# Search units between halves of the last key products, weight pieces and loads in a new order

## The diff under test

Each of the two key products of the last slice is issued in its two halves (over the contraction), with one search unit behind each half: 4 units there instead of 1, so 20 units are done ahead of step 0 instead of 18, and step 0 itself issues its scores without units among them. `WORK` has a new order: the sizes of the weight rows begin at step 4 instead of 7, the last piece is at step 51 instead of 55, and the pieces `low` and `value_bias` go from steps 5 and 3 to 39 and 45. The memsets of three tiles become a piece of their own (`zeros`, step 18), and GpSimd's addition of the bias to `own` is now part of `value_bias`. On SyncE the loads of the first three weight tiles are issued between the store and the load of the last keys, and six small loads (`o_b`, `o_wT`, `fast_bT`, `v_lr`, `u_rows`, `gate`), which stood there, follow behind.

```diff
--- before.py
+++ after.py
@@ -333,12 +333,12 @@
         table.lend(("v", 7))
 
 
-        WORK = ((3, "value_bias", 0), (5, "low", 0), (7, "size", 0), (9, "size", 1), (11, "w1", 0), (12, "size", 2),
-                (13, "w1", 1), (15, "size", 3), (17, "w1", 2), (19, "size", 4), (20, "w1", 3), (21, "size", 5),
-                (23, "w1", 4), (24, "size", 6), (27, "w1", 5), (28, "size", 7), (29, "w1", 6), (31, "w1", 7),
-                (32, "u", 0), (33, "half_size", 0), (35, "half_size", 1), (39, "w2", 0), (41, "w2", 1),
-                (43, "half_size", 2), (44, "ut", 0), (45, "half_size", 3), (47, "ut", 1), (49, "scale", 0),
-                (51, "w2", 2), (55, "w2", 3))
+        WORK = ((4, "size", 0), (5, "size", 1), (7, "w1", 0), (9, "size", 2), (11, "w1", 1), (12, "size", 3),
+                (15, "w1", 2), (17, "size", 4), (18, "zeros", 0), (19, "w1", 3), (20, "size", 5), (21, "size", 6),
+                (23, "w1", 4), (25, "size", 7), (27, "w1", 5), (28, "w1", 6), (29, "w1", 7), (30, "u", 0),
+                (31, "half_size", 0), (33, "half_size", 1), (35, "ut", 0), (36, "ut", 1), (37, "w2", 0),
+                (39, "low", 0), (41, "w2", 1), (43, "half_size", 2), (44, "half_size", 3), (45, "value_bias", 0),
+                (47, "scale", 0), (49, "w2", 2), (51, "w2", 3))
 
         def weight_uses(what, n):
             return {"value_bias": [("vo",)], "low": [("low",)], "w1": [("w1", n)], "ut": [("ut", n)],
@@ -509,16 +509,17 @@
                                    stop=(k == KC - 1))
                 ins.then_inc(s_projected, 1)
 
-            def other_keys(s, t):
+            def other_keys(s, t, half=None):
                 first, end, _, _ = TILES[t]
-                i, bank = lend(("rk", s, t))
+                i, bank = lend(("rk", s, t)) if half in (None, 0) else (USE["rk", s, t][0], banks[USE["rk", s, t][0]])
                 if s == 0 and t == 0:
                     e.wait_ge(s_const_k, 16)
-                for k in range(KC):
+                for k in range(KC) if half is None else (half,):
                     convolved(s, k)
                     ins = e.matmul(bank[0:end - first, :], kw[:, k, first:end], xd[:, s, k, :], start=(k == 0),
                                    stop=(k == KC - 1))
-                ins.then_inc(s_filled[i], 1)
+                    if k == KC - 1:
+                        ins.then_inc(s_filled[i], 1)
 
             def values_of(pair):
                 i, bank = lend(("v", pair))
@@ -838,18 +839,21 @@
             values_of(6)
             done = max_scores(done, 36)
             place_max(0)
-            other_keys(3, 0)
+            for k in range(KC):
+                other_keys(3, 0, k)
+                done = max_scores(done, done + 2)
             for step, (b, j) in enumerate(STEP):
                 at, end = (2 * goal[step] if step else done), 2 * goal[step + 1]
                 for gp in range(GP):
-                    if at < end:
+                    if at < end and step:
                         score_and_search(step, gp, at)
                         at += 2
                     else:
                         score_pair(step, gp)
                     if step == 0 and gp == 0:
-                        other_keys(3, 1)
-                        at = max_scores(at, at + 2)
+                        for k in range(KC):
+                            other_keys(3, 1, k)
+                            at = max_scores(at, at + 2)
                         values_of(7)
                     if gp == GP - 1:
                         max_scores(at, end)
@@ -1182,12 +1186,14 @@
             reduce_max(14, 16)
             combine_max(0)
             split_max(0)
-            reduce_max(16, 19)
+            reduce_max(16, 20)
             lower_keys(3, 0)
-            reduce_max(19, 20)
+            reduce_max(20, 21)
             lower_keys(3, 1)
+            reduce_max(21, 22)
             for step, (b, j) in enumerate(STEP):
-                reduce_max(goal[step], goal[step + 1])
+                if step:
+                    reduce_max(goal[step], goal[step + 1])
                 if j == BLOCK_STEPS[b] - LEAD and b + 1 < NB:
                     combine_max(b + 1)
                     split_max(b + 1)
@@ -1583,12 +1589,19 @@
 
             def weights(what, n):
                 if what == "low":
-
-                    j, k = USE["low",]
-                    e.wait_ge(s_filled[j], k + 1)
+                    split_low()
+                elif what == "zeros":
+
+                    for s in range(2):
+                        e.wait_ge(s_kout[s], STORES * 16)
                     for zeros in (u_turned, *y3):
                         e.memset(zeros[:, :].bitcast(F32), 0.0).then_inc(s_low_zero, 1)
-                    split_low()
+                elif what == "value_bias":
+                    i, k = USE["vo",]
+                    e.wait_ge(s_emptied[i], k + 1)
+                    e.wait_ge(s_own_norm, TT)
+                    e.tensor_tensor(own[:, :, :], own[:, :, :], ob_all[:, :].unsqueeze(1).broadcast_to([P, TT, C]),
+                                    ALU.add).then_inc(s_biased, 1)
                 elif what == "size":
                     scales_of_fc(n)
                     ternary_of_fc(n)
@@ -1634,13 +1647,6 @@
             for step, (b, j) in enumerate(STEP):
                 if j == 2 and b > 0:
                     divide_sums(b - 1)
-                if step == BEGIN[1]:
-
-                    i, k = USE["vo",]
-                    e.wait_ge(s_emptied[i], k + 1)
-                    e.wait_ge(s_own_norm, TT)
-                    e.tensor_tensor(own[:, :, :], own[:, :, :], ob_all[:, :].unsqueeze(1).broadcast_to([P, TT, C]),
-                                    ALU.add).then_inc(s_biased, 1)
                 if step in weights_at:
                     weights(*weights_at[step])
                 if step in tail_at and tail_at[step] == "project":
@@ -1724,10 +1730,7 @@
                 e.dma_start(proj_rows, w_proj[c * P:(c + 1) * P, :]).then_inc(s_wrow[c], 16)
 
             def weights(what, n):
-                if what == "value_bias":
-                    for f in range(AHEAD):
-                        load_fc(f)
-                elif what == "w1":
+                if what == "w1":
                     load_fc(n + AHEAD)
                     if n == FT - 1:
                         load_proj(0)
@@ -1770,13 +1773,15 @@
             for s in range(NSC):
                 store_keys(s)
                 if s == NSC - 1:
-
-                    for dst, src in ((ob_all[:, :], row_of_all(o_b).broadcast_to([P, C])),
-                                     (ow[:, :, :], contraction(o_wT)), (fbT[:, :], fast_bT), (vlr[:, :], v_lr),
-                                     (u_all[:, :, :], u_rows.rearrange("p (f r) -> p f r", r=R)),
-                                     (gate_all[:, :], row_of_all(gate).broadcast_to([P, 1]))):
-                        e.dma_start(dst, src).then_inc(s_late, 16)
+                    for f in range(AHEAD):
+                        load_fc(f)
                 place_keys(s)
+
+            for dst, src in ((ob_all[:, :], row_of_all(o_b).broadcast_to([P, C])),
+                             (ow[:, :, :], contraction(o_wT)), (fbT[:, :], fast_bT), (vlr[:, :], v_lr),
+                             (u_all[:, :, :], u_rows.rearrange("p (f r) -> p f r", r=R)),
+                             (gate_all[:, :], row_of_all(gate).broadcast_to([P, 1]))):
+                e.dma_start(dst, src).then_inc(s_late, 16)
             for step, (b, j) in enumerate(STEP):
                 if j == BLOCK_STEPS[b] - LEAD + 1 and b + 1 < NB:
                     place_max(b + 1)
```

## What the kernel has to compute

```python
# attention on the layer-normed x (1, 4096, 256), 16 heads of 16
q = x @ q_w.T + q_b
xd = conv1d(x, conv_w, stride 2, padding 1, one group per channel) + conv_b    # 2048 rows
k = xd @ k_w.T + k_b;  v = xd @ v_w.T + v_b
att = softmax(q k^T / 4);  x = x + (att v) @ out_w.T + out_b
# feed-forward on the layer-normed x
ternary(w) = clip(round(w / scale), -1, 1) * scale,  scale = mean |w| of a row
h = x @ ternary(w_fc).T + gate * (x @ v.T @ fast_b.T @ u.T)
r = max(h, 0);  x = x + (r * r) @ ternary(w_proj).T
```

## Where the time went without the edit

| | before |
|---|---|
| time, median of 3 runs | 315.49 us (313.27 to 317.97) |
| profiled execution, own time | 313.49 us |
| its span (slowest core, core 6) | 312.0 us |
| spans of the 8 cores | 306.1 to 312.0 us |
| TensorE busy | 284.3 us (91%) |
| VectorE busy | 232.3 us (74%), of it the maxima 155.2 us in 128 instructions of 1,225 ns |
| ScalarE busy | 206.3 us (66%) |
| GpSimd busy | 116.9 us (37%) |
| chain that ended last, by engine | PE 58%, DVE 10%, issue 7%, DMA 6%, ACT 6%, POOL 5%, SP's queue 5% |

### Profiler output for the unedited kernel

How to read it: one execution, slowest core, us unless ns; L and a number is a source line. 1 busy time by engine, 2 the same in 40 slices (tenths; PEclk the granted TensorE clock), 3 DMA queues, 4 the chain that set the end, 5 groups by cost and what they waited for, 6 DMA issues and landing times.

```text
span 312.0 us, 7431 instructions; the slowest of 8 cores (306.1 to 312.0 us)
## 1 busy us (share of the span) xinstructions
PE 284.3 (91%) x2349; PEld 164.9 (53%) x2349; DVE 232.3 (74%) x355; ACT 206.3 (66%) x407; POOL 116.9 (37%) x152
## 2 busy tenths in 40 slices
PE   3876999999977999998999999988999999898984
PEld 3732655535454554554555554544555554556974
DVE  1789987887786557898899998887889852581455
ACT  1168796333455447998989989877988868564061
POOL 8234550300000024888585581785268600200000
PEclk9999999999998558999999999999999999999999
DMA  5980356416697700000000002001000000000001
GB/s 129 328 284 34 83 161 169 97 34 145 176 196 139 151 1 3 9 28 4 19 18 21 2 3 67 4 3 41 28 4 0 2 3 2 2 2 2 1 34 36
DMA packets 13413, 19.24 MB, mean 62 GB/s; under 512 B 1920, under 2 KB 6848, under 8 KB 13376
## 3 DMA queue, kind: packets, MB, share of 16 engines
q1 hardware_dynamic: 13088, 18.69, 23.0%
q10 hardware_dynamic: 288, 0.08, 0.2%
HBM read 14.05 MB, written 4.46 MB: 59 GB/s over the span
## 4 chain that ended last, share of the span: by engine, by line
PE 58%; DVE 10%; issue 7%; DMA 6%; ACT 6%; POOL 5%; SPq 5%; DVEq 0%; POOLq 0%; ACTq 0%
PE bank L646 17%; PE bank L627 11%; PE wide L567 7%; PE bank L508 4%; DVE maxes L985 3%; ACT ring L1320 3%; DMA k_parts<-k_split 3%; DVE stats L903 2%; SPq L1685 2%; DMA gate_all<-gate 2%; DMA own<-x_own 2%; PE bank L532 2%; PE bank L519 2%; PE wide L609 1%; PE bank L609 1%
## 5 line engine op out<-in xcount | busy, mean ns | idle before, releaser
L985 DVE TENSOR_REDUCE maxes<-wide 128x2 f32<-128x1024 f32 x128 | 155.2, 1225 | 28.5 <-PE wide L567 27.2
L1320 ACT ACTIVATE ring<-bank 128x512 f32<-128x512 f32 x231 | 125.4, 598 | 32.4 <-PE bank L627 21.0
L567 PE MATMUL wide<-keys,queries 50*128 50x512 f32 x256 | 92.3, 468 | 0.0
L627 PE MATMUL bank<-queries,keys 50*128 50x256 f32 x432 | 84.1, 315 | 4.5 <-DVE maxes L985 2.7
L646 PE MATMUL bank<-ring,values 128*17 128x256 f32 x1008 | 82.2, 399 | 1.9 <-ACT oT L1326 0.7
L627 PEld LDWEIGHTS bank<-queries,keys 50*128 50x128 f32 x432 | 57.0, 195 | 46.9 <-issue 46.6
L567 PEld LDWEIGHTS wide<-keys,queries 50*128 50x128 f32 x256 | 45.0, 191 | 8.7 <-issue 8.7
L1493 POOL TENSOR_TENSOR rstd<-meanvar,half 128x4 f32<-128x4 f32 (+1 forms) x11 | 10.8, 978 | 54.2 <-DVE meanvar L911 54.2
L646 PEld LDWEIGHTS bank<-ring,values 128*17 128x17 f32 x1008 | 17.2, 96 | 20.4 <-issue 7.5
L1590 POOL MEMSET u_turned<- 128x1024 f32 x1 | 1.0, 956 | 51.7 <-PE bank L670 51.7
L1506 POOL TENSOR_TENSOR rden<-oT,inverse 128x8 f32<-128x8 f32 x7 | 11.6, 1661 | 22.1 <-ACT oT L1351 21.5
(11 more groups left out here) (192 smaller groups left out, 366.9 us busy)
## 6 DMA issues: line engine op xcount, KB each, us to landing
x_early<-x SPq DMA_DIRECT2D x4, 512.0 KB, 11.2
x_late<-x SPq DMA_DIRECT2D x4, 512.0 KB, 13.2
k_parts<-k_split SPq DMA_DIRECT2D x8, 256.0 KB, 3.9
keys<-k_parts SPq DMA_DIRECT2D x16, 128.0 KB, 4.1
keys<-k_parts SPq DMA_DIRECT2D x8, 256.0 KB, 5.3
k_parts<-k_split SPq DMA_DIRECT2D x8, 128.0 KB, 5.1
prep<-w_fc SPq DMA_DIRECT2D x8, 128.0 KB, 2.0
prep<-w_proj SPq DMA_DIRECT2D x2, 512.0 KB, 3.5
```

Of the source, the lines that this page charges most:

```text
L567: ins = e.matmul(wide[n % 2][:, half_rows * BANK:(half_rows + 1) * BANK], queries[rows, q // QT, hp, q % QT * P:(q % QT + 1) * P], keys[ro ...
L627: ins = e.matmul(bank[:, i * nq * P:(i + 1) * nq * P], keys[rows, hp, kt * P:(kt + 1) * P], queries[rows, q0 // QT, hp, :])
L985: e.tensor_reduce(maxes[:, BLOCKS[b][0], q, 2 * gp:2 * gp + 2, at], wide[n % 2][:, :].rearrange("p (j n) -> p j n", j=2), AX_X, ALU.max) \
L1320: e.activation(probs[n % RING], banks[USE["s", n][0]], ACT.Exp).then_inc(s_exp, 1)
```

## Measured

Change in run time: -3.0%.

| | before | after |
|---|---|---|
| time, median of 4 runs each | 315.74 us (313.27 to 317.97) | 305.08 us (304.69 to 306.74) |
| ratio after to before | | 0.9698, 95% interval 0.9627 to 0.9768 |
| profiled execution, own time | 313.49 us | 306.74 us |
| its span (slowest core) | 312.0 us (core 6) | 305.2 us (core 1) |
| spans of the 8 cores | 306.1 to 312.0 us | 299.6 to 305.2 us |

The change makes the kernel 3.0% faster by the ratio. Ratios are of mean times and leave out executions over 1.5% above the fastest of the same kernel on the same chip or with one die's clock low throughout (of before, those from 314.8 up to 339.12 us; of the search units alone, 327.74 and 334.19 us), so here they show less than the medians, which differ by 3.4%.

What follows compares the result with a forecast made beforehand. VectorE was taken to pace steps 1 to 3, TensorE to be tighter from about 105 us. Gaps of 3.3 us (1.3 and 2.0) and 1.5 us of clock off 315.5 gave 310.7, say 310.5 us, range 305.5 to 315.0.

Steps and rivals of the forecast that it cites:

- the 1.35 us of idle time ahead of step 1: TensorE idle behind the last value product; spreading two more units between key product halves should remove about 1.3 us.
- the wait for the late loads: TensorE idle at step 3 ahead of the value bias product; moving that to step 45 should remove 2.0 us.
- the move of the product itself and of the other weight pieces: Value bias product, small memsets and other weight pieces: they only move, with no gain counted.
- the clock give back 1.5 us: Less idling may shorten half clock on the slowest cores; about 1.5 of 5.9 us between cores 6 and 5 counted.
- the steps paced by VectorE: Steps 1 to 3, VectorE busy 9.02 of 10 us; they remain, so only about 1.5 us of clock gain counted.
- The path to a slower kernel: Weight rows delay last keys' placement, GpSimd late at steps 27 to 29, half clock longer: 318 us; over 2% slower 0.05.

Runs made afterwards that it cites:

- the search units alone: The kernel before with the search units between the halves of the last key products and nothing else; 317.81 and 313.81 us, ratio 1.0125 (0.9948 to 1.0303).

## Looking back

### Why the prediction was right in direction and too small

The kernel went from 315.74 to 305.08 us in the median. The main cause of the 10.7 us is this: before, TensorE stood idle at three places between 85 and 115 us, for 1.35 us ahead of step 1 (all cores), for 0.9 to 3.2 us at step 3, where the product of the value bias waits for late loads (four cores), and for 1.06 us behind the piece `low` (six cores), and behind such an idle time a core was often granted half of TensorE's clock (1.2 in place of 2.4 GHz) for several microseconds. In the profile of before five cores fell behind the first, the three that waited 2.0 to 3.2 us behind the second, and two of six behind the third. The change takes the second and the third away, together with the products of those two pieces, and shortens the first to 0.65 us. That the half clock comes from these idle times is shown by a run that changed nothing but to fill them with useless products of TensorE: the granted clock was 1.00 on all eight cores between 88 and 125 us.

The time between the first and the fourth reduction of `maxs` (from just ahead of step 0 to about step 21) fell from 77.0 to 69.0 us in the mean of the cores, and the rest behind it grew by 0.5 us; on the slowest core of each profile, which sets the time, that stretch fell from 80.0 to 73.0 us.

The 8.1 us in that stretch divide like this, by one profiled execution of each kernel. At full clock and without a wait for the late loads the old order needs 71.5 us there (a core of the run with the search units alone), the new kernel 68.0 us, so 3.5 us are steady work and waits. Cores that kept the full clock in the other runs split them: about 1.4 us for `value_bias` (71.5 to 70.1 with it alone moved late), 1.6 us for `low` and the 1.06 us behind it (70.1 to 68.5 with both moved late), and 0.5 us for all the rest of the new order and the search units, which is hardly more than the spread between such cores (68.0 to 68.5). Above its 71.5 us before lies by 5.5 us in the mean: 1.0 us is the wait at step 3 (2.0, 2.0, 3.2 and 0.9 us on four cores, none on four), and about 4.5 us, as the difference, half clock. After lies 0.9 us above its 68.0, through a wait for the row maxima (1.95 us on one core, 0.85 on another, so 0.35 in the mean) and the half clock behind it. So of the gain 3.5 us are work and steady waits, about 0.7 us waits for loads, and about 3.9 us half clock.

Point by point:

- The prediction counted the 1.35 us of idle time ahead of step 1 as 1.3 us of gain. Wrong in kind. Only half of it went (0.65 us remain, a wait for ScalarE), and VectorE sets the pace there, so TensorE catches up: with this idle time and full clock two cores took 68.2 us for the stretch, and cores of the new kernel 68.0 to 68.5 us. Its worth is the clock behind it. Putting five useless products into just this idle time took the kernel with the new order of pieces and loads but the old place of the search units from 306.34 to 304.03 us (medians of four executions each, on two chips), and the stretch from 69.8 to 68.4 us in the mean of the cores.
- It counted the wait for the late loads as 2.0 us. That was read from the slowest core. Four of the eight cores did not wait for the loads: their granted clock between 88 and 98 us was 0.58 to 0.83, so they came to step 3 late enough. The three that waited 2.0 to 3.2 us had 1.00 there. One loss hid the other. With only this wait removed (`value_bias` late, `low` left at step 5) the kernel took 312.47 us, a ratio of 1.0032 (0.9956 to 1.0109): no gain clear of noise.
- It put the move of the product itself and of the other weight pieces at nothing. Wrong, and this was missed on the other cores, six of which show 1.06 us of idle time behind `low`. About 3 us left the stretch with these two pieces, and only 0.5 us came back behind it, where they went (steps 39 and 45). With only these two pieces moved late the kernel took 307.55 us, a ratio of 0.9854.
- It let the clock give back 1.5 us, as the steps paced by VectorE remain. This is the term that was mis-sized: about 3.9 us in the mean of the cores, over twice as much. Its reason was wrong too: in the new kernel the same steps run with TensorE busy 9.14 of 10 us at a granted clock of 1.00, and on the slowest core before with 8.49 of 10 us at 1.00 as well. In the profile of before the clock fell behind single idle times of 1.06 to 3.24 us, not with the pace of those steps.
- The path to a slower kernel, keys placed late and GpSimd late at steps 27 to 29, did not occur: TensorE waits for neither in the profile of after. What does appear is the wait of 1.95 us for the row maxima on one core, with a granted clock of 0.78 between 115 and 125 us behind it. Whether the new order of the loads brings it is not shown: with the same loads and the old place of the search units no core had it.
- Sum and range: 310.5 us was 5.4 us too high, and the measured median of 305.08 us lies 0.4 us below the range that began at 305.5 us. By the ratio (0.9698 of 315.5 us is 306.0 us) it lies just inside. A change within 2% was held more likely (0.60) than the one of 3.0% that came (0.35).

On the clock, the Trainium skill, "TensorE: Matmul & The Clock Gate", section "HAM oscillation — how this bites in real kernels", describes the same pattern: TensorE waits for data, its clock is halved, and the next work starts at the low rate. The trace agrees: the product behind the wait at step 3 took 2.05 us on core 6 before, behind a wait of 2.00 us, and 1.10 us on core 2, which kept its clock behind 0.85 us. The section "A second HAM failure mode: psum-queue depth-cycling" of that page says that short, frequent idle times between groups of matmuls are enough. Here a single one of 1.35 us was enough on six of eight cores, in the run with the new order and the old place of the search units.

### What to carry to other kernels

Look at the granted clock of every core in the stretch that a change touches, and at what TensorE did just ahead of each fall: an idle time of a microsecond that looks free, because another engine paces the work, can cost more than its own length through the clock (1.4 or 2.8 us here, behind 1.35 us). Where the slowest of eight cores sets the time, such causes may have to go together: here removing one of three brought nothing clear of noise, and removing two and halving the third brought 3%. Read a wait on several cores before its length goes into a sum, and check a suspected clock loss by putting a measured length of useless products into the idle time alone.

### What the runs showed of the hardware

With the same program and the same idle time of 1.35 us of TensorE ahead of step 1, in one execution (new order of pieces and loads, old place of the search units), two cores kept the full clock and six fell, and the stretch from the first to the fourth reduction of `maxs` took 68.2 us on two cores, 69.5 to 69.7 on three and 71.0 on three: the loss comes in nearly equal portions of 1.4 us. An idle time of 0.65 us at the same place, in the kernel after, was followed by a granted clock of 1.00 on all eight cores. One product of a 128x128 tile of 4-byte floats took two instructions and 0.25 us at full clock when issued one behind the other (18 instructions in 2.27 us).
